# Down weights of an expert slot held as one high-low pair tile, the output joined from two halves of a bank

## The diff under test

The high and low down weights lie side by side in one tile (`down[...][:, j, 0, :]` and `[:, j, 1, :]`), so that the high features are multiplied with both in one pass of 512 columns into a whole bank, and the low features with the high weights in a pass of 256 columns into its first half. ScalarE copies the second half of the bank, multiplied with the gate, into a new tile `y_part`, after it has split the next slot's weights. VectorE then multiplies the first half with the gate and adds `y_part` in one instruction.

```diff
--- before.py
+++ after.py
@@ -213,10 +213,9 @@
             wlo[1] = sb("wlo1", [P, J, STEP_W], F32R, shared_phase)
 
 
-        ring, dhi, dlo = [None] * RING, [None, None], [None, None]
+        ring, down = [None] * RING, [None, None]
         ring[0] = sb("ring0", [P, J, STEP_W])
-        dhi[1] = sb("dhi1", [P, J, D], F32R)
-        dlo[1] = sb("dlo1", [P, J, D], F32R)
+        down[1] = sb("down1", [P, J, 2, D], F32R)
         xrow = sb("xrow", [P, RING, D])
 
         slot_h = sb("slot_h", [P, 2, BANK])
@@ -228,9 +227,9 @@
         sb("rest_of_wlo1", [P, (2 * J * STEP_W - TOP * N // P * D) // D - SLOTS, D])
         ring[2] = sb("ring2", [P, J, STEP_W])
         ring[3] = sb("ring3", [P, J, STEP_W])
-        dhi[0] = sb("dhi0", [P, J, D], F32R)
-        dlo[0] = sb("dlo0", [P, J, D], F32R)
+        down[0] = sb("down0", [P, J, 2, D], F32R)
         xrowT = sb("xrowT", [P, C, P])
+        y_part = sb("y_part", [P, 2, D])
         token_no = sb("token_no", [P, N])
         places = sb("places", [P, DIRECT, N])
 
@@ -296,6 +295,7 @@
             sem("slot_down_ps"), sem("result_row_ready"), sem("y_rows_ready"), sem("y_rows_out"))
         slot_hhi_ready, slot_hlo_ready, dhi_ready, dlo_ready = (
             sem("slot_hhi_ready"), sem("slot_hlo_ready"), sem("dhi_ready"), sem("dlo_ready"))
+        y_part_ready = sem("y_part_ready")
         picked_in = [sem(f"picked{t}_in") for t in range(T)]
         y_ready, y_out = sem("y_ready"), sem("y_out")
 
@@ -797,9 +797,11 @@
                 pe.wait_ge(dlo_ready, 2 * slot + half + 1)
                 for j in range(4 * half, 4 * half + 4):
                     h = slice((j % 4) * P, (j % 4 + 1) * P)
-                    for p, (hp, wp) in enumerate(((slot_hhi, dhi), (slot_hhi, dlo), (slot_hlo, dhi))):
-                        ins = mm(bank(SLOT_OUT_BANKS[b % 2], 0, D), hp[:, half, h], wp[b % 2][:, j, :],
-                                 (j, p) == (0, 0), (j, p) == (J - 1, 2))
+                    out = bank(SLOT_OUT_BANKS[b % 2])
+                    pe.matmul(out, slot_hhi[:, half, h], down[b % 2][:, j, :, :].rearrange("p s d -> p (s d)"),
+                              start=j == 0, stop=False, skip_group_check=True)
+                    ins = pe.matmul(out[:, 0:D], slot_hlo[:, half, h], down[b % 2][:, j, 0, :],
+                                    start=False, stop=j == J - 1, skip_group_check=True)
                 if half == 1:
                     ins.then_inc(slot_down_ps, 1)
 
@@ -944,7 +946,7 @@
             def split_down(b, half):
 
                 steps = slice(4 * half, 4 * half + 4)
-                act.activation(dhi[b % 2][:, steps, :], ring[b][:, steps, C * P:STEP_W], ACT.Copy
+                act.activation(down[b % 2][:, steps, 0, :], ring[b][:, steps, C * P:STEP_W], ACT.Copy
                                ).then_inc(dhi_ready, 1)
 
             def first_split_down(half):
@@ -974,6 +976,15 @@
                 act.wait_ge(slot_gelu, 2 * slot + half + 1)
                 act.activation(slot_hhi[:, half, :], slot_h[:, half, :], ACT.Copy).then_inc(slot_hhi_ready, 1)
 
+            def low_products(slot, b):
+
+                act.wait_ge(slot_down_ps, slot + 1)
+                act.wait_ge(notes_in, 16)
+                act.wait_ge(y_rows_ready, slot + 1)
+                act.activation(y_part[:, b % 2, :], bank(SLOT_OUT_BANKS[b % 2], D, D), ACT.Copy,
+                               scale=slot_notes[:, bass.ds(slot, 1), 1:2].rearrange("p s n -> p (s n)")
+                               ).then_inc(y_part_ready, 1)
+
             def slot_step(slot, b, n, last=False):
                 slot_features(slot, 1)
                 if not last:
@@ -982,6 +993,7 @@
                     split_down(after, 0)
                     slot_features(slot + 1, 0)
                     split_down(after, 1)
+                low_products(slot, b)
 
             slot_features(0, 0)
             with act.Fori(0, SLOTS // RING) as turn:
@@ -1272,8 +1284,8 @@
             def split_down(slot, b, half):
                 steps = slice(4 * half, 4 * half + 4)
                 dve.wait_ge(dhi_ready, 2 * slot + half + 1)
-                dve.tensor_tensor(dlo[b % 2][:, steps, :], ring[b][:, steps, C * P:STEP_W],
-                                  dhi[b % 2][:, steps, :].bitcast(F32), ALU.subtract).then_inc(dlo_ready, 1)
+                dve.tensor_tensor(down[b % 2][:, steps, 1, :], ring[b][:, steps, C * P:STEP_W],
+                                  down[b % 2][:, steps, 0, :].bitcast(F32), ALU.subtract).then_inc(dlo_ready, 1)
 
             mine = {"T": probT_copy, "x_bias": x_bias, "S": max_chunk, "W": weigh, "mixT": mixT_copy, "proj": x1_stats,
                     "norm2": norm2, "norm3": norm3,
@@ -1309,12 +1321,11 @@
                 if not last:
                     split_down(slot + 1, (b + 1) % RING, 0)
                     low_features(slot + 1, 0)
-                dve.wait_ge(slot_down_ps, slot + 1)
-                dve.wait_ge(notes_in, 16)
-                dve.tensor_scalar(y_rows[:, bass.ds(slot, 1), :].rearrange("p s d -> p (s d)"),
-                                  bank(SLOT_OUT_BANKS[b % 2], 0, D),
-                                  slot_notes[:, bass.ds(slot, 1), 1:2].rearrange("p s n -> p (s n)"), None, ALU.mult
-                                  ).then_inc(y_rows_ready, 1)
+                dve.wait_ge(y_part_ready, slot + 1)
+                dve.scalar_tensor_tensor(y_rows[:, bass.ds(slot, 1), :].rearrange("p s d -> p (s d)"),
+                                         bank(SLOT_OUT_BANKS[b % 2], 0, D),
+                                         slot_notes[:, bass.ds(slot, 1), 1:2].rearrange("p s n -> p (s n)"),
+                                         y_part[:, b % 2, :], ALU.mult, ALU.add).then_inc(y_rows_ready, 1)
                 if not last:
                     split_down(slot + 1, (b + 1) % RING, 1)
```

## What the kernel has to compute

```python
def _L0_ffn_ref(x, centroids, routing_bias, Wfc_r, Wproj_r, Wfc_sh, Wproj_sh):
    raw = jnp.einsum('bsd,ed->bse', x, centroids)
    routing_scores = jax.nn.sigmoid(raw)
    balanced = jax.nn.sigmoid(raw + routing_bias)
    _, top_idx = jax.lax.top_k(balanced, TOP_K)            # 2 of 8 experts
    gathered = jnp.take_along_axis(routing_scores, top_idx, axis=-1)
    top_w = jax.nn.softmax(gathered, axis=-1)
    combine = jnp.sum(jax.nn.one_hot(top_idx, E, dtype=x.dtype) * top_w[..., None], axis=-2)
    ...
    h_r = jax.nn.gelu(jnp.einsum('bsd,efd->bsef', x, Wfc_r), approximate=False)
    expert_out = jnp.einsum('bsef,edf->bsed', h_r, Wproj_r)
    routed_out = jnp.einsum('bsed,bse->bsd', expert_out, combine)
    return x + shared_out + routed_out
```

## The kernel as it stood

| what | value |
|---|---|
| median of three runs | 273.4 us |
| profiled execution, own time | 272.08 us |
| span of the profiled execution | 270.3 us |
| granted TensorE clock, mean | 0.987 of full speed |
| TensorE busy | 247.8 us (92%) |
| VectorE, ScalarE busy | 152.1 us (56%), 135.9 us (50%) |
| slots 2 to 13 | 6.66 us each, TensorE busy 0.9 or more |
| chain of waits in that stretch | TensorE alone: 6.44 us (56 matmul records) and 0.22 us (2 records) a slot |
| VectorE idle there | 19.8 us waiting for ScalarE's `slot_hhi`, 2.8 us for `dhi` |
| ScalarE idle there | 24.7 us waiting for TensorE's hidden features |
| last 12.9 us (from 257.4 us) | the chain of waits passes VectorE, then TensorE, VectorE, TensorE, VectorE |

### Its profile

One profiled execution on the slowest core, in us unless ns is written; L12 is line 12 of the kernel. 1 busy time (PEld: TensorE's weight loads), 2 busy tenths in 40 slices (PEclk: granted clock), 3 DMA queues, 4 the chain that ended last, 5 costly groups with the idle time before them and its releaser, 6 DMA issues.

```text
span 270.3 us, 5049 instructions
## 1 busy us (share of the span) xinstructions
PE 247.8 (92%) x1888; PEld 212.1 (78%) x1888; DVE 152.1 (56%) x362; ACT 135.9 (50%) x263; POOL 57.0 (21%) x72
## 2 busy tenths in 40 slices
PE   2899899979997999979999579999999999999984
PEld 2676646456465688969999469999999999999973
DVE  0912433534637669756871334666666666666682
ACT  1224205042242595878653535666666666666630
POOL 5100000000101001001047764322222222222250
PEclk9899999999999999999999989999999999999999
DMA  7999999999999979943412606899999999950132
GB/s 225 398 376 387 399 409 365 342 396 387 353 363 387 373 158 369 430 175 116 196 40 93 104 1 136 297 364 352 356 359 354 352 359 356 354 213 19 57 120 78
DMA packets 32898, 74.12 MB, mean 274 GB/s; under 512 B 5832, under 2 KB 25552, under 8 KB 30576
## 3 DMA queue, kind: packets, MB, share of 16 engines
q1 hardware_dynamic: 31616, 71.12, 74.8%
q0 software_dynamic: 1264, 2.76, 2.8%
HBM read 67.56 MB, written 6.32 MB: 273 GB/s over the span
## 4 chain that ended last, share of the span: by engine, by line
PE 59%; SPq 15%; DVE 7%; ACT 7%; DMA 5%; issue 3%; another core or an unknown queue 1%; DVEq 0%; POOL 0%; ACTq 0%
PE psum L512 51%; SPq L338 8%; PE psum L747 5%; DMA ctx<-ctx_dram 5%; SPq L327 3%; SPq L335 3%; ACT hraw L923 2%; ACT L923 1%; ACT whi L906 1%; ACT hhi L927 1%; PE psum L769 1%; PE psum L596 1%; DVE xs L1300 1%; DVE stats L1006 1%; DVE xn L1013 1%
## 5 line engine op out<-in xcount | busy, mean ns | idle before, releaser
L512 PE MATMUL psum<-xrowT,ring 128*128 128x128 f32 x480 | 58.4, 275 | 0.0
L512 PEld LDWEIGHTS psum<-xrowT,ring 128*128 128x128 f32 x480 | 56.2, 192 | 0.1
L1275 DVE TENSOR_TENSOR dlo<-ring,dhi 128x1024 fp32r<-128x1024 f32 x30 | 36.8, 1226 | 4.6 <-ACT dhi L947 4.1
L1294 DVE TENSOR_TENSOR slot_hlo<-slot_h,slot_hhi 128x512 fp32r<-128x512 f32 x30 | 21.2, 706 | 30.5 <-ACT slot_hhi L975 29.8
L512 PE MATMUL psum<-dhi,slot_hhi 128*128 128x256 f32 x120 | 36.4, 304 | 1.0 <-DVE slot_hlo L1294 0.9
L973 ACT ACTIVATE slot_h<-psum 128x512 f32<-128x512 f32 x30 | 18.0, 599 | 35.2 <-PE psum L512 35.2
L497 POOL DMA_INDIRECT results_dram<-y_rows,result_row x13 | 21.4, 1644 | 61.6 <-DVE y_rows L1314 59.4
L512 PE MATMUL psum<-dhi,slot_hlo 128*128 128x256 f32 x120 | 33.9, 282 | 0.0
L512 PE MATMUL psum<-dlo,slot_hhi 128*128 128x256 f32 x120 | 33.8, 282 | 0.0
L947 ACT ACTIVATE dhi<-ring 128x1024 fp32r<-128x1024 f32 x30 | 31.2, 1041 | 0.0
L462 POOL TENSOR_TENSOR rstd<-veps,neghalf 128x1 f32<-128x1 f32 x8 | 4.8, 594 | 108.7 <-DVE veps L1008 108.7
(11 more groups left out here) (187 smaller groups left out, 445.2 us busy)
## 6 DMA issues: line engine op xcount, KB each, us to landing
ring<-experts_dram SPq DMA_DIRECT2D x15, 2048.0 KB, 7.9
ctx<-ctx_dram SPq DMA_DIRECT2D x8, 1536.0 KB
ctxT<-ctxT_dram SPq DMA_DIRECT2D x4, 2048.0 KB, 11.7
ctxT<-ctxT_dram SPq DMA_DIRECT2D x4, 1154.0 KB, 14.2
raw<-experts_dram SPq DMA_DIRECT2D x2, 2048.0 KB, 11.4
slot_x_dram<-zeros SPq DMA_DIRECT2D x1, 1920.0 KB, 18.1
xrow<-slot_x_dram SPq DMA_DIRECT2D x15, 128.0 KB
squares<-squares_dram SPq DMA_DIRECT2D x1, 1285.0 KB, 14.8
```

Source lines behind the costliest of these rows:

```text
L512: return pe.matmul(out, lhsT, rhs, start=first, stop=last)
L1275: dve.tensor_tensor(dlo[b % 2][:, steps, :], ring[b][:, steps, C * P:STEP_W], dhi[b % 2][:, steps, :].bitcast(F32), ALU.subtract).then_inc ...
L1294: dve.tensor_tensor(slot_hlo[:, half, :], slot_h[:, half, :], slot_hhi[:, half, :].bitcast(F32), ALU.subtract).then_inc(slot_hlo_ready, 1)
```

## Forecast, written ahead of the run

TensorE was taken to bound the kernel at 6.66 us a slot. Of the merge's 1.4 us about 1.0 should stay, the join costs 1.0 us at the end, net zero: 273.4 us, between 271.0 and 276.3.

## Measured

Run time went up by 1.6%.

Over ten executions each, the changed kernel takes 277.95 us (274.55 to 278.88) and the kernel before 273.17 us (270.83 to 277.38). The ratio is 1.0161, with a 95% interval of 1.0107 to 1.0215: slower by 1.6%. Measured a second time on one chip, with six and eleven executions, it is 282.22 against 278.50 us, a ratio of 1.0129 (1.0101 to 1.0157). Both intervals hold 1.013.

What follows compares the result with a forecast made beforehand.

Steps and rivals of the forecast that it cites:

- What the merge saves: TensorE's down projection in the slots: merging two passes saves 0.012 us a block, 0.1 a slot, 1.4 over 15 slots.
- step of 0.119 us: TensorE's 256-column passes: twelve take 1.71 us, less the pipeline's 0.28, so 0.119 us each against 0.107 at 2.4 GHz.
- Where the time can go: Slot loop: the join adds a new loop through TensorE, ScalarE and VectorE, 6.59 us against TensorE's 6.56.
- the length of that loop: Slot loop: 3.16, 1.04, 0.38, 1.54, 0.42 and about 0.05 us make 6.59, some 0.1 less by overlap.
- Three terms: Slot loop: 3.16 us from hidden features to ScalarE's split, 0.38 for its copy, nothing between copy and VectorE's output.
- 0.05 of semaphores: Slot loop: about 0.05 us for semaphores, the last item in the loop's 6.59 us.
- The overlap: Slot loop: some 0.1 us off the 6.59 us where ScalarE's instructions overlap.
- The other two terms: Slot loop: 1.54 us from VectorE's output to the rows' copy; then that copy's 0.42 and about 0.05 of semaphores.
- tied: Slot loop: the join's loop at 6.59 us ties with TensorE's 6.56, so about 1.0 of 1.4 us should stay.
- The end: Last slots: VectorE's output about 0.6 us later and ScalarE's 0.38 us copy before the last output, together 1.0 us.
- The range: Whole kernel: 271.0 to 276.3 us, with chance 0.86 within 2%, 0.05 faster and 0.09 slower by over 2%.
- The strongest way to a slower end: Slot loop: ScalarE's copy and VectorE's two-input instruction 0.2 us more each, 7.0 us a slot, 279.5 us; slower by over 2%: 0.09.

## Looking back

### Why the prediction was wrong

The main cause of the slowdown: the join closed a loop through three engines that takes 6.84 us a slot, more than the 6.66 us that TensorE needed before. With the three narrow passes put back and the join kept, a slot still took 6.84 us; with the join left out it took 6.58; with VectorE's copy of the transposed rows moved ahead of its low split, and join and merge both kept, 6.59.

The forecast was 273.4 us, no change, with a range up to 276.3; the change gave 277.95 us, a ratio of 1.016 (1.011 to 1.022), and 1.013 (1.010 to 1.016) when both kernels were measured again on one chip.

- **What the merge saves.** Forecast 0.1 us a slot, 1.4 us in all, from a narrow pass's step of 0.119 us against 0.107 of columns. With the merge alone (no copy by ScalarE, the second half of the bank left out) the slots took 1.03 us less and the kernel 0.998 of its time before (0.995 to 1.001). The term was right in kind and a third too large. Its step of 0.119 us was right by luck. It came from twelve passes that take 1.71 us in the profile of before, less 0.28 us for the last one's duration, divided by 12; but twelve passes have eleven steps. The first of them, right behind a wait, took 0.22 us to the next, and that filled the gap:

```profile
262.73 0.39 PE L512 MATMUL psum<-dhi,slot_hhi 128*128 128x256 f32 x1 [0.89 <-DVE slot_hlo L1294]
...
262.95 0.28 PE L512 MATMUL psum<-dlo,slot_hhi 128*128 128x256 f32 x1
...
263.07 0.28 PE L512 MATMUL psum<-dhi,slot_hlo 128*128 128x256 f32 x1
```

  So these rows already held the 0.10 us of a slower restart that the loop's sum left out. The page "TensorE: Matmul & The Clock Gate" of the Trainium skill, section "Wait — 56ns, not 53.3ns?", puts a fixed 2.5 ns onto each warm matmul; by that a merged pass would save 2.5 ns, which by estimate is 0.3 us in 120 passes. The runs show 9 ns, so here the measurement decides.
- **Where the time can go.** The loop was named rightly, with all its members: TensorE's hidden features, ScalarE's weight split, ScalarE's copy, VectorE's output, its low split, its copy of the rows.
- **The step that failed: the length of that loop.** The prediction added the loop up to "6.59 us, some 0.1 less where ScalarE's instructions overlap", said that this "ties with TensorE's 6.56", and concluded that "of the 1.4 us about 1.0 should stay". The loop takes 6.84 us. Three terms were too short. TensorE, once it has stood still, needs 3.25 us and not 3.16 from the start of its hidden half to ScalarE's split, as its first matmuls are slower (16 records in 2.05 us instead of 1.95). ScalarE's copy with a scale for each row takes 0.45 us and not the 0.38 of a Gelu of the same size. From the end of that copy to the start of VectorE's output 0.19 us pass, for which the sum had nothing; its 0.05 of semaphores went to the last handoff, to TensorE. The overlap gives back 0.09, as forecast. The other two terms held: 1.53 us against 1.54 from the output to the rows' copy, 0.47 against 0.47 from there to TensorE.
- **Why a small error cost the forecast.** The two lengths were taken as tied, 6.56 us for TensorE against 6.49 to 6.59 for the loop, and the tie was booked as a saving. Above the tie, each 0.1 us of the loop is 1.4 us of kernel time; below it, nothing. From the start of the first slot's Gelu to that of the last it took 97.66 us with the loop in force, and 94.33 us with the rows' copy moved ahead of the low split: 3.3 us for 14 slots.
- **The end.** Forecast 1.0 us, measured 1.24: VectorE's additions come 0.74 us later (0.6 was put), and the last copy stands for 0.51 us between the last pass and the last output (0.38 was put). Another 0.31 us lie in an execution's own time beyond the span (2.11 against 1.80 us), which nothing in the profile of before could tell. With the rows' copy moved and the join taken from the last two slots as well, the end was 1.06 us shorter, and the kernel took 0.994 (0.990 to 0.997) of its time before, 277.16 against 277.99 us by the medians.
- **The range.** Its upper edge of 276.3 us allowed for 1% over the forecast. The strongest way to a slower end was told as 0.2 us more each for ScalarE's copy and VectorE's two-input output, a loop of 7.0 us and 279.5 us. The real loop of 6.84 us went more than half that way from 6.59, by one or two tenths at each of three places; VectorE's output was none of them, it took 0.48 us as before.

Open: with the rows' copy moved the kernel took 1.007 of its time before (279.52 against 277.99 us), 0.9 to 1.4 us more than its slots, its end and its time beyond the span explain; what passes in the 0.19 us between ScalarE's copy and VectorE's output; and what the time beyond the span is made of.

### What to carry to other kernels

An engine that is 50% busy can still set the pace. Once work of a busy engine waits for a new handoff, add up the whole loop, with the handoffs and the slower restart, and compare it with the busy engine's own time. A tie on paper is no safety: what the loop is longer by is paid in every turn, and what it is shorter by wins nothing. Look in such a case not at the chain of waits but for the busy engine's name as a waiter in the list of waits. The handoff may have to stay. Then put what the busy engine waits for as early as it can go in the fixed order of the engine between, ahead of work that it does not need. Here moving one instruction of 0.42 us ahead of another of 1.22 took 3.3 us out of the slots; the whole kernel gained less, from 1.013 to 1.007 of its time before.

### What the runs showed of the hardware that was not expected

- **Additions of VectorE beside additions of GpSimd.** At the end both engines add rows in SBUF. In the changed kernel their work overlaps, and VectorE's four additions take 2.60 us and its low features behind them 1.09 us. With the three narrow passes put back and the join kept, the DMA that GpSimd waits for came later relative to them, and the same instructions took 1.80 and 0.69 us:

```profile
266.87 1.80 DVE L1313 TENSOR_TENSOR xs<-xs,picked 128x256 f32<-128x256 f32 x4
268.71 0.69 DVE L1307 TENSOR_TENSOR slot_hlo<-slot_h,slot_hhi 128x512 fp32r<-128x512 f32 x1
269.21 3.08 POOL L504 TENSOR_TENSOR xs<-xs,picked 128x256 f32<-128x256 f32 x4 [8.40 <-DMA picked<-results_dram]
```

  This is 1.2 us on the path that sets the end, and from the last slot's Gelu to the end of the span that kernel took 11.76 us, the changed one 12.78. The page "SBUF — State Buffer" of the Trainium skill, section "SBUF: two separate sides", says that the two engines share a pair of ports, held by one for a whole instruction, also when VectorE reads two inputs from SBUF while GpSimd reads SBUF. The trace agrees: each of VectorE's four additions takes 0.42 to 0.43 us in the kernel with the narrow passes, where they end before GpSimd's begin, and up to 0.83 us in the changed one, where they overlap.
- **Handoffs inside the loop and outside it.** From the end of ScalarE's copy to VectorE's output it is 0.19 us in the slots of the changed kernel's hardware loop (232.68 + 0.45 to 233.32) and 0.03 to 0.05 in the three unrolled ones (266.84 + 0.45 to 267.32). No run tells why.
- **A stretch that moves by 6 us by itself.** The kernel before reached the Gelu of its first slot at 163.37 us in one profile and at 169.40 in another, from which the rows below are. ScalarE's wait ahead of its Gelu at 156.78 us was 9.19 us there (none between 145 and 164 us was over 3.00 in the other profile), with a releaser that the profile doesn't place, and the granted clock fell with the idle TensorE, which was busy for 2.48 us of these ten (columns: window, its length, busy us and count of PE, PEld, DVE, ACT, POOL, then the granted clock, DMA share, GB/s):

```profile
150.00:160.00 10.00, 2.48 (x12) 2.34 (x11) 1.65 (x2) 1.75 (x3) 6.50 (x7) 0.59 0.27 53
160.00:170.00 10.00, 9.10 (x59) 8.36 (x59) 3.19 (x7) 4.52 (x10) 5.06 (x5) 0.73 0.15 15
```

  In the next stretch the granted clock was still 0.73 of full speed on average, so part of it ran at 1.2 instead of 2.4 GHz, with TensorE busy for 9.10 us of ten. A change worth 1% has to be read from the stretch it touches, not from the two medians alone.
